# Edge pass of a graph attention layer: the weighting reads the exponents from PSUM, and the steps on that bank wait for it

## The chip, the cores and the metric

The kernel runs on one core of a Trainium2 chip. The metric is the device time of one launch in microseconds (us). Engines are named as the profile names them: PE (matmul), PEld (weight load of the same engine), DVE (vector), ACT (scalar), POOL (general purpose, here it issues the gathers) and SP (issues the other DMAs). Each engine takes its instructions in program order. They meet only through semaphores: a wait names a semaphore and a count, and an instruction adds to a semaphore when it is done.

## The reference, cut to what matters

The whole program is a layer norm, a graph attention branch, a linear attention branch, and a mixture of experts. Only the graph attention's pass over 100,000 edges, sorted by target node `dst`, is touched. It has 8 heads of 32 numbers:

```python
h = (x @ W.T).reshape(n, H, D)
alpha = einsum(h[src], a_src) + einsum(h[dst], a_dst) + sum(relu(edge_attr @ edge_W.T + edge_b) * h[dst], -1)
alpha = where(alpha >= 0, alpha, 0.2 * alpha)
ex = exp(alpha - segment_max(alpha, dst)[dst])
attn = ex / segment_sum(ex, dst)[dst]
out = segment_sum(h[src] * attn[..., None], dst)
```

The kernel sums `h[src] * ex` and `ex` itself in one go (a row has 33 columns per head, the last a 1), and divides later.

## The kernel before, in words

Edges are worked in visits of 128 edges (one edge per partition). A batch is 16 visits, that is 8 pairs, or four quarters of 4 visits. There are 55 batches. Their code stands in loops whose body holds three batches (three buffer sets); 17 such bodies run, with four batches outside the loop. The three batches of a body are called here, in order, kind C (the first after the loop's jump back), kind A and kind B (the last before the jump). There are 16 jumps back.

Three batches are in work at the same time, one stage apart. During batch n an engine does, quarter by quarter, parts of three stages:

- new, batch n: PE encodes the edge attributes (`encode`, L820) and fetches target rows by a one-hot matmul (`fetch`, L833); ACT applies relu (`encoded`, L755, tile `enc`); DVE multiplies (`multiply`, L914, tile `prod`) and reduces (L919) to the logits `alpha`.
- met, batch n-1: the logits are turned by PE (L851), DVE scans for each target's running maximum (L956, L958), PE meets the ends of visits (L855), DVE finishes the maximum and writes `shifted` (L965 to L974). ACT then does `exponents`: the exponents `ex_t` (L775), and two one-column steps, `rise` (L776) and `fade` (L778). PE turns `ex_t` back to one edge per partition (L863, `ps_ex`), after a small matmul that reads `best` (L860, one column of `ps_ends`).
- old, batch n-2: DVE weights the gathered rows with the exponents (`weigh`, L927, one instruction of 128x1056 per quarter), ACT makes the one-hot matrix of the targets (`distances` L763, `hot_rows` L770, tile `onehot_f`), PE sums by target (`collect`, L845, 8 instructions a quarter in the trace), and DVE adds the sums to the accumulator (`accumulate`, L937).

`ps_alpha`, `ps_ex`, `ps_ends` and `ps_fade` are four column ranges of one PSUM bank, which the profile calls `ps_misc`. Before the change ACT copies `ps_ex` to SBUF at the end of the batch (`turned_back`, L783, tile `ex`), and the weighting one batch later reads the copy.

The order on each engine is the order of the code. In the fourth quarter of a batch it is, on ACT: relu of pair 6, `ex_t`, `rise`, `fade`, two distances, relu of pair 7, two distances, `hot_rows`, the copy. On DVE: the weighting of the fourth quarter, product of pair 6, an accumulation, product of pair 7, an accumulation, two small steps (L977, L979), a reduction, the one-hot of the next batch (L905), and then the next batch's first weighting and product. On PE: encode and fetch of pairs 6 and 7, the two small steps on `ps_misc` (L860, L863), the collects of the fourth quarter, and then encode and fetch of the next batch.

Of the kernel before, what the change touches and what calls it, by code (L numbers as in the profile page):

```python
# [21 lines left out]
ALU = mybir.AluOpType  # L22
# [3 lines left out]
P = 128  # L26
N, C = 6250, 256
E = 100000
H, D = 8, 32
HW = D + 1  # L30
# [17 lines left out]
VB = 2 * PB  # L48
# [25 lines left out]
def allocators(nc, ctx):  # L74
    def sb(name, shape, dt=F32):
        return ctx.enter_context(nc.sbuf_tensor(name, shape, dt))

    def ps(name, shape, dt=F32):
        return ctx.enter_context(nc.psum_tensor(name, shape, dt))

    used = []

    def sem(name):
        used.append(nc.alloc_semaphore(name))
        return used[-1]

    def give_back():

        if used:
            nc.clear_and_free_semaphores(used)  # L90
            nc.all_engine_barrier()

    ctx.callback(give_back)
    return sb, ps, sem
# [533 lines left out]
def edge_pass(nc, k):  # L628


    with ExitStack() as ctx:
        sb, ps, sem = allocators(nc, ctx)
# [8 lines left out]
        enc = sb("enc", [P, 2, 2, ROW])  # L641
        prod = sb("prod", [P, 8, ROW])
        alpha = sb("alpha", [P, 3, VB, H])
        ex = sb("ex", [P, 3, VB, H])
        weighted = sb("weighted", [P, 8, ROW])
        away = sb("away", [P, 4, P])
        onehot_f = sb("onehot_f", [P, 8, P])
# [15 lines left out]
        ps_alpha, ps_ex, ps_ends, ps_fade = ps_misc[:, 0:P], ps_misc[:, P:2 * P], ps_misc[:, 2 * P:2 * P + 2 * VB + 2], ps_misc[:, 304:304 + H]  # L663
# [8 lines left out]
        onehot_ready, prod_done, reduced = sem("onehot_ready"), sem("prod_done"), sem("reduced")  # L672
        logits_step, logits_ready, turned, best_step, ends_ready, ends_met = (
            sem("logits_step"), sem("logits_ready"), sem("logits_turned"), sem("best_step"), sem("ends_ready"), sem("ends_met"))
        shifted_ready, rise_ready, exp_ready, fade_ready, ex_turned, ex_ready = (
            sem("shifted_ready"), sem("rise_ready"), sem("p_exp_ready"), sem("fade_ready"), sem("ex_turned"), sem("ex_ready"))
        sel_ready, fade_met, faded = sem("sel_ready"), sem("fade_met"), sem("faded")
        weighted_ready, away_ready, onehot_f_ready, summed, added = (
            sem("weighted_ready"), sem("away_ready"), sem("onehot_f_ready"), sem("summed"), sem("added"))
# [59 lines left out]
        @block.scalar  # L739
        def _(act):  # L740
            act.sem_inc(hd_done, 4)
            act.sem_inc(enc_taken, 1)
            act.sem_inc(prod_done, 2)
            act.sem_inc(reduced, 2)
            act.sem_inc(shifted_ready, 3)
            act.sem_inc(faded, 1)
            act.sem_inc(ex_ready, 1)
            act.sem_inc(weighted_ready, 12)
            act.sem_inc(summed, 4)

            def encoded(n, p):
                w = n * PB + p
                act.wait_ge(enc_done, w + 1)
                act.wait_ge(prod_done, w + 1)
                nc.scalar.activation(enc[:, p % 2].rearrange("p v (h d) -> p v h d", d=HW)[:, :, :, 0:D],  # L755
                                     ps_enc[:, :, :].rearrange("p v (h d) -> p v h d", d=D), ACT.Relu).then_inc(enc_taken, 1)

            def distances(n, q, pair):
                for b in range(2):
                    v = 2 * pair + b  # L760
                    if b == 0 and pair == 0:
                        act.wait_ge(onehot_f_ready, n * 4 + (q + 1))
                    nc.scalar.activation(away[:, v, :], k.iota_row[:, :], ACT.Abs, scale=-1.0,  # L763
                                         bias=k.local_col[:, bass.ds(n * VB + (4 * q + v), 1)]).then_inc(away_ready, 1)

            def hot_rows(n, q):
                act.wait_ge(away_ready, n * VB + (4 * q + 4))
                act.wait_ge(summed, n * PB + (2 * q + 2))
                a = 4 * (q % 2)
                nc.scalar.activation(onehot_f[:, a:a + 4, :], away[:, :, :], ACT.Relu, scale=-1.0, bias=1.0).then_inc(onehot_f_ready, 1)  # L770

            def exponents(m):
                act.wait_ge(shifted_ready, m + 4)
                act.wait_ge(ex_turned, m + 1)
                nc.scalar.activation(ex_t[:, :], shifted[:, :], ACT.Exp).then_inc(exp_ready, 1)  # L775
                nc.scalar.activation(rise[:, :], ps_ends[:, 1:2], ACT.Relu, scale=-1.0, bias=best[:, 0:1]).then_inc(rise_ready, 1)  # L776
                act.wait_ge(rise_ready, m + 1)
                nc.scalar.activation(fade[:, :], rise[:, :], ACT.Exp, scale=-1.0).then_inc(fade_ready, 1)  # L778

            def turned_back(m, s):  # L780
                act.wait_ge(ex_turned, m + 2)
                act.wait_ge(weighted_ready, m * 4 + 4)
                nc.scalar.copy(ex[:, s].rearrange("p v h -> p (v h)"), ps_ex[:, :]).then_inc(ex_ready, 1)  # L783

            def batch(n, j, new, met, old):
                for q in range(4):
                    for pair in range(2):
                        if new:
                            encoded(n, 2 * q + pair)
                        if met and q == 3 and pair == 0:  # L790
                            exponents(n - 1)
                        if old:
                            distances(n - 2, q, pair)
                    if old:
                        hot_rows(n - 2, q)
                if met:
                    turned_back(n - 1, (j + 2) % 3)

            act.sem_inc(ex_turned, 1)
            act.sem_inc(onehot_f_ready, 1)  # L800
            batch(0, 0, True, False, False)
            batch(1, 1, True, True, False)
            batch(2, 2, True, True, True)
            with act.Fori(0, TURNS) as it:
                for j in range(3):
                    batch(it * 3 + (3 + j), j, True, True, True)
            batch(NBATCH - 1, 0, True, True, True)
            batch(NBATCH, 1, False, True, True)
            batch(NBATCH + 1, 2, False, False, True)

        @block.tensor
        def _(pe):
# [35 lines left out]
            def turn_logits(m, s):  # L848
                pe.wait_ge(logits_ready, m + 1)
                pe.wait_ge(shifted_ready, m + 3)  # L850
                nc.tensor.transpose(ps_alpha[:, :], alpha[:, s].rearrange("p v h -> p (v h)"), k.ident[:, :]).then_inc(turned, 1)  # L851

            def meet_ends(m):
                pe.wait_ge(ends_ready, m + 1)
                nc.tensor.matmul(ps_ends[:, 2:2 * VB + 2], k.same_h[:, :], ends[:, :, :].rearrange("p v t -> p (v t)"),  # L855
                                 start=True, stop=True).then_inc(ends_met, 1)

            def turn_back(m):
                pe.wait_ge(rise_ready, m + 1)
                nc.tensor.matmul(ps_ends[:, 1:2], k.last_visit[:, :], best[:, P - 1:P], start=True, stop=True)  # L860
                pe.wait_ge(exp_ready, m + 1)
                pe.wait_ge(ex_ready, m + 1)
                nc.tensor.transpose(ps_ex[:, :], ex_t[:, :], k.ident[:, :]).then_inc(ex_turned, 1)  # L863

            def meet_fades(m):
                pe.wait_ge(sel_ready, m + 1)
                pe.wait_ge(faded, m + 1)
                pe.wait_ge(ex_ready, m + 2)
                nc.tensor.matmul(ps_fade[:, :], row_sel[:, :], fade_by_h[:, :], start=True, stop=True).then_inc(fade_met, 1)

            def batch(n, j, new, met, old):
# [28 lines left out]
        def _(dve):  # L900
# [20 lines left out]

            def weigh(m, q, s):
                if q == 0:
                    dve.wait_ge(ex_ready, m + 2)
                dve.wait_ge(summed, m * PB + (2 * q + 2))
                b = 4 * (q % 2)
                nc.vector.tensor_tensor(weighted[:, b:b + 4, :].rearrange("p v (h d) -> p v h d", d=HW),  # L927
                                        rows[s][:, 4 * q:4 * q + 4, 0:ROW].rearrange("p v (h d) -> p v h d", d=HW),
                                        ex[:, s, 4 * q:4 * q + 4, :].unsqueeze(3).to_broadcast([P, 4, H, HW]), ALU.mult).then_inc(weighted_ready, 1)

            def accumulate(m, p, tile):
                dve.wait_ge(summed, m * PB + (p + 5))
# [1080 lines left out]
```

## Time and profile before

| | us |
|---|---|
| median of 3 runs | 2895.06 (2886.08 to 2897.09) |
| the profiled execution's own time | 2896.13 |
| its span in the profile | 2894.4 |
| stretch of the edge pass looked at | 500 to 1780 |
| whole span: PE, DVE, ACT, POOL busy | 2050.4, 1861.5, 1198.5, 1314.7 |

The profile shows one execution. Busy time is the time in which an engine has an instruction in work. In the timeline, a row gives the start, the duration, the engine and line, what is written and read, and, in brackets, how long the engine had been idle before it and what ended that idle time. The edge pass takes up roughly 1300 of the 2894 us.

### The profile page before, as it was taken

To read this page: it belongs to the slowest core of one execution; us is meant where nothing else is said; L and a number is where in the kernel's file an instruction comes from. 1 tells how busy PE (TensorE), PEld (TensorE's weight loads), DVE (VectorE), ACT (ScalarE), POOL (GpSimd) and SP (SyncE) were. 2 spreads that over 40 slices of the span, in tenths; PEclk is the share of its full clock that TensorE was granted. 3 is DMA by queue.
4 is the path that set the end of the run, shared out by engine and by line. 5 is a ranking of instruction groups with operands and counts; after the bars stand their busy time and mean duration, and the time that the engine had idled before them with its cause. 6 is when DMAs were issued, how large, how long until landed. Compare 5 with 4: busy or idle time off the path is not lost. (4 is left out here: it accounts for less than half of the span.)

```text
span 2894.4 us, 57278 instructions
## 1 busy us (share of the span) xinstructions
PE 2050.4 (71%) x12411; PEld 1696.8 (59%) x12412; DVE 1861.5 (64%) x4137; ACT 1198.5 (41%) x3065; POOL 1314.7 (45%) x1309
## 2 busy tenths in 40 slices
PE   0294704777777777777777775443499999999995
PEld 0263502555555555555555554443499999999994
DVE  4678587988889988989988988641133333333331
ACT  0163542555555555545555554112233333333331
POOL 3021006777777777777777775017422222122221
PEclk9597957999999999999999998556699999999997
DMA  6236426766666666666666664327422222222223
GB/s 176 83 141 171 122 74 189 194 190 186 191 194 191 195 191 192 193 183 194 195 192 192 192 195 136 106 98 252 164 37 37 37 35 36 35 37 37 37 35 102
DMA packets 259038, 393.23 MB, mean 136 GB/s; under 512 B 44366, under 2 KB 207289, under 8 KB 258679
## 3 DMA queue, kind: packets, MB, share of 16 engines
q1 hardware_dynamic: 189659, 227.31, 26.5%
q0 software_dynamic: 62912, 158.45, 22.3%
q10 hardware_dynamic: 6348, 6.40, 0.7%
q14 instruction: 108, 0.88, 0.1%
q8 instruction: 11, 0.18, 0.0%
HBM read 315.93 MB, written 82.50 MB: 138 GB/s over the span
## 5 line engine op out<-in xcount | busy, mean ns | idle before, releaser
L731 POOL DMA_INDIRECT rows<-h_rows,row_idx x880 | 958.4, 1089 | 311.0 <-issue 264.9
L845 PE MATMUL ps_sum<-weighted,onehot_f 128*128 128x264 f32 x1760 | 495.9, 429 | 329.1 <-ACT onehot_f L770 252.4
L845 PEld LDWEIGHTS ps_sum<-weighted,onehot_f 128*128 128x128 f32 x1760 | 343.0, 205 | 417.8 <-DVE acc L937 251.7
L755 ACT ACTIVATE enc<-ps_enc 128x512 f32<-128x512 f32 x440 | 261.5, 594 | 643.7 <-PE ps_enc L820 625.4
L1762 POOL DMA_INDIRECT node_out<-e_out,node_row x105 | 163.1, 1553 | 628.7 <-ACT e_out L1837 619.0
L833 PE MATMUL ps_hd<-hd,onehot 128*128 128x264 bf16 x2640 | 382.0, 282 | 25.7 <-DVE prod L914 12.0
L1793 PE MATMUL e_ps_ht<-e_rows_t,w_now 128*128 128x128 f32 x3360 | 394.1, 276 | 0.0
L1793 PEld LDWEIGHTS e_ps_ht<-e_rows_t,w_now 128*128 128x128 f32 x3360 | 385.1, 193 | 0.3 <-ACT e_rows_t L1829 0.3
L1803 PE MATMUL e_ps_y<-w_t,hidden_t 128*128 x1680 | 379.9, 379 | 0.0
L1899 DVE TENSOR_SCALAR hidden_t<-e_ps_ht,b_cols 128x128 f32<-128x128 f32 x420 | 118.4, 344 | 401.1 <-PE e_ps_ht L1793 400.9
L1803 PEld LDWEIGHTS e_ps_y<-w_t,hidden_t 128*128 128x128 f32 x1680 | 311.0, 190 | 39.3
L914 DVE TENSOR_TENSOR prod<-enc,ps_hd 128x528 f32<-128x528 f32 x440 | 306.5, 698 | 42.8 <-PE ps_hd L833 36.5
L927 DVE TENSOR_TENSOR weighted<-rows,ex 128x1056 f32<-128x1056 f32 x220 | 274.7, 1249 | 57.0 <-issue 56.9
L833 PEld LDWEIGHTS ps_hd<-hd,onehot 128*128 128x128 bf16 x2640 | 262.8, 100 | 76.4 <-issue 25.7
L763 ACT ACTIVATE away<-iota_row,local_col 128x128 f32<-128x128 f32 x880 | 299.7, 391 | 0.2
L919 DVE TENSOR_REDUCE alpha<-prod 128x32 f32<-128x1056 f32 x220 | 273.6, 1244 | 0.1
L820 PE MATMUL ps_enc<-enc_w,ea_t 128*128 128x256 bf16 x880 | 176.3, 283 | 89.3 <-DMA ea_t<-ea_part_rows 86.3
L1837 ACT ACTIVATE e_out<-e_ps_y,row_weight 128x256 f32<-128x256 f32 x105 | 49.7, 473 | 377.2 <-PE e_ps_y L1803 377.2
L937 DVE TENSOR_TENSOR acc<-acc,ps_sum 128x264 f32 x440 | 185.4, 421 | 4.6 <-PE ps_sum L845 2.2
L820 PEld LDWEIGHTS ps_enc<-enc_w,ea_t 128*128 128x128 bf16 x880 | 74.3, 102 | 182.9 <-DMA ea_t<-ea_part_rows 86.7
L770 ACT ACTIVATE onehot_f<-away 128x512 f32<-128x512 f32 x220 | 138.5, 630 | 19.3 <-PE ps_sum L845 0.7
L1904 DVE COPY w_now<-w_t 128x1024 f32 x106 | 73.6, 694 | 106.3 <-issue 105.5
(350 smaller groups left out, 2441.8 us busy)
## 6 DMA issues: line engine op xcount, KB each, us to landing
hd<-hd_part_rows SPq DMA_DIRECT2D x440, 198.0 KB
loc_row<-local_rows SPq DMA_DIRECT2D x110, 256.0 KB
w_in<-in_W SPq DMA_DIRECT2D x16, 1024.0 KB
rows<-h_rows,row_idx POOLq DMA_INDIRECT x880
list_rows<-zero_rows SPq DMA_DIRECT2D x53, 260.0 KB, 7.5
e_rows<-list_rows SPq DMA_DIRECT2D x106, 130.0 KB
hd_part_rows<-h_parts SPq DMA_DIRECT2D x49, 198.0 KB, 2.0
h_rows<-h_row SPq DMA_DIRECT2D x49, 136.0 KB, 1.7
```

What stands on the lines that cost most here:

```text
L731: pool.indirect_dma_start(rows[s][:, v, :], None, k.h_rows[:, :], bass.IndirectOffsetOnAxis(ap=src_idx[s][:, v:v + 1], axis=0)).then_inc(r ...
L755: nc.scalar.activation(enc[:, p % 2].rearrange("p v (h d) -> p v h d", d=HW)[:, :, :, 0:D], ps_enc[:, :, :].rearrange("p v (h d) -> p v h ...
L763: nc.scalar.activation(away[:, v, :], k.iota_row[:, :], ACT.Abs, scale=-1.0, bias=k.local_col[:, bass.ds(n * VB + (4 * q + v), 1)]).then_i ...
L820: last = nc.tensor.matmul(ps_enc[:, v, :], ea_t[half][:, c:c + P], k.enc_w[:, :], start=True, stop=True)
L833: last = nc.tensor.matmul(ps_hd[:, 2 * (p % 2) + v, 0:ROW], onehot[half][:, c:c + P], hd[p % 4][:, i * ROW:(i + 1) * ROW], start=i == 0, s ...
L845: last = nc.tensor.matmul(ps_sum[p % 2][:, 0:ROW], onehot_f[:, b, :], weighted[:, b, :], start=v == 0, stop=v == 1)
L914: nc.vector.tensor_tensor(prod[:, b:b + 2, :], enc[:, p % 2], ps_hd[:, 2 * (p % 2):2 * (p % 2) + 2, 0:ROW], ALU.mult).then_inc(prod_done, 1)
L919: nc.vector.tensor_reduce(alpha[:, s, 4 * q:4 * q + 4, :].rearrange("p v h -> p (v h)"), heads(prod[:, b:b + 4, :].rearrange("p v c -> p ( ...
L927: nc.vector.tensor_tensor(weighted[:, b:b + 4, :].rearrange("p v (h d) -> p v h d", d=HW), rows[s][:, 4 * q:4 * q + 4, 0:ROW].rearrange("p ...
L937: nc.vector.tensor_tensor(k.acc[:, at, :], k.acc[:, at, :], ps_sum[p % 2][:, 0:ROW], ALU.add).then_inc(added, 1)
L1793: last = nc.tensor.matmul(ps_ht[n][:, m * P:(m + 1) * P], w1[s][:, 2 * a + n, m * P:(m + 1) * P], rows_t[s][:, a * P:(a + 1) * P], start=a ...
L1803: last = nc.tensor.matmul(ps_y[s][:, 0:C], hidden_t[s][:, m, :], k.w2_t[:, bass.ds(e * 4 + m // 2, 1), (m % 2) * C:(m % 2 + 1) * C], start ...
```

## The change

The SBUF tile `ex`, the copy into it (`turned_back`) and its semaphore `ex_ready` go. The weighting reads `ps_ex` in PSUM. The weighting's first quarter waits for the turn itself (`ex_turned`). As the bank is now read by DVE during the four weightings of a batch, each step of PE or ACT on that bank waits until the weighting that stands in the same quarter is done: `meet_fades` for the first quarter's, `turn_logits` for the second's, `meet_ends` for the third's, and `rise` on ACT for the fourth's. `turn_back` on PE follows `rise`.

```diff
@@ exponents (ACT)
                 nc.scalar.activation(ex_t[:, :], shifted[:, :], ACT.Exp).then_inc(exp_ready, 1)
+                act.wait_ge(weighted_ready, m * 4 + 12)
                 nc.scalar.activation(rise[:, :], ps_ends[:, 1:2], ACT.Relu, scale=-1.0, bias=best[:, 0:1]).then_inc(rise_ready, 1)
...
-            def turned_back(m, s):
-                act.wait_ge(ex_turned, m + 2)
-                act.wait_ge(weighted_ready, m * 4 + 4)
-                nc.scalar.copy(ex[:, s].rearrange("p v h -> p (v h)"), ps_ex[:, :]).then_inc(ex_ready, 1)
...
@@ turn_logits, meet_ends, turn_back, meet_fades (PE)
                 pe.wait_ge(shifted_ready, m + 3)
+                pe.wait_ge(weighted_ready, m * 4 + 10)
...
                 pe.wait_ge(ends_ready, m + 1)
+                pe.wait_ge(weighted_ready, m * 4 + 11)
...
                 pe.wait_ge(exp_ready, m + 1)
-                pe.wait_ge(ex_ready, m + 1)
...
                 pe.wait_ge(faded, m + 1)
-                pe.wait_ge(ex_ready, m + 2)
+                pe.wait_ge(weighted_ready, m * 4 + 13)
...
@@ weigh (DVE)
                 if q == 0:
-                    dve.wait_ge(ex_ready, m + 2)
+                    dve.wait_ge(ex_turned, m + 2)
...
-                                        ex[:, s, 4 * q:4 * q + 4, :].unsqueeze(3).to_broadcast([P, 4, H, HW]), ALU.mult).then_inc(weighted_ready, 1)
+                                        ps_ex[:, 4 * q * H:(4 * q + 4) * H].rearrange("p (v h) -> p v h", h=H).unsqueeze(3).to_broadcast([P, 4, H, HW]), ALU.mult).then_inc(weighted_ready, 1)
```

`weighted_ready` starts at 12 and each weighting adds 1, so the count m * 4 + 12, for m = n - 1, is reached by the fourth weighting of batch n - 2, the one that stands in the same quarter.

## Rows read from the trace of the kernel before

**Rows 1.** Windows, 500 to 1780: busy time (and count) by engine, TensorE clock, DMA

```profile
500.00:1780.00 1280.00, 945.13 (x5536) 718.65 (x5534) 1148.89 (x2088) 660.75 (x1720) 933.25 (x895) 0.95 0.67 189
```

**Rows 2.** Waits, 500 to 1780: engine, line, waited for; us, times, longest

```profile
DVE weighted L927 <- issue: 56.9, 17, 4.3
...
POOL row_idx L724 <- DVE weighted L927: 33.0, 18, 2.8
DVE prod L914 <- PE ps_hd L833: 32.3, 33, 2.0
```

**Rows 3.** Timeline of ACT, fourth quarter of a batch of kind A

```profile
1210.80 0.25 ACT L776 ACTIVATE rise<-ps_misc,best 128x1 f32<-128x1 f32 x1
...
1213.07 0.63 ACT L770 ACTIVATE onehot_f<-away 128x512 f32<-128x512 f32 x1
...
1217.81 0.60 ACT L755 ACTIVATE enc<-ps_enc 128x512 f32<-128x512 f32 x1 [3.96 <-PE ps_enc L820]
```

**Rows 4.** Timeline of DVE, the same stretch

```profile
1210.78 1.25 DVE L927 TENSOR_TENSOR weighted<-rows,ex 128x1056 f32<-128x1056 f32 x1
...
1218.58 0.70 DVE L914 TENSOR_TENSOR prod<-enc,ps_hd 128x528 f32<-128x528 f32 x1 [1.59 <-PE ps_hd L833]
```

**Rows 5.** Timeline of PE, the same stretch, then the same place at 1360

```profile
1213.83 3.73 PE L845 MATMUL ps_sum<-weighted,onehot_f 128*128 128x264 f32 x8 [1.71 <-ACT onehot_f L770]
...
1360.90 2.04 PE L845 MATMUL ps_sum<-weighted,onehot_f 128*128 128x264 f32 x8 [1.71 <-ACT onehot_f L770]
```

**Rows 6.** Windows: the slow collects, then a fast group of them; columns as Rows 1

```profile
1213.80:1217.20 3.40, 3.37 (x8) 2.53 (x9) 3.19 (x6) 0.05 (x1) 2.17 (x4) 0.53 0.78 226
...
1237.20:1239.10 1.90, 1.90 (x9) 1.55 (x10) 1.90 (x6) 0.09 (x1) 1.07 (x3) 1.00 0.69 240
```

**Rows 7.** Timeline of DVE, the batch of kind A that begins at 1357.86

```profile
1357.86 1.25 DVE L927 TENSOR_TENSOR weighted<-rows,ex 128x1056 f32<-128x1056 f32 x1
...
1364.11 0.70 DVE L914 TENSOR_TENSOR prod<-enc,ps_hd 128x528 f32<-128x528 f32 x1
```

**Rows 8.** Timelines of a batch of kind C: ACT, DVE, PE

```profile
1188.43 0.25 ACT L776 ACTIVATE rise<-ps_misc,best 128x1 f32<-128x1 f32 x1
...
1187.70 1.25 DVE L927 TENSOR_TENSOR weighted<-rows,ex 128x1056 f32<-128x1056 f32 x1
...
1190.17 0.70 DVE L914 TENSOR_TENSOR prod<-enc,ps_hd 128x528 f32<-128x528 f32 x1 [0.27 <-ACT enc L755]
...
1194.59 0.70 DVE L914 TENSOR_TENSOR prod<-enc,ps_hd 128x528 f32<-128x528 f32 x1 [0.32 <-PE ps_hd L833]
...
1191.53 2.04 PE L845 MATMUL ps_sum<-weighted,onehot_f 128*128 128x264 f32 x8 [1.79 <-ACT onehot_f L770]
```

**Rows 9.** Timelines of a batch of kind B: DVE, PE

```profile
1236.53 0.70 DVE L914 TENSOR_TENSOR prod<-enc,ps_hd 128x528 f32<-128x528 f32 x1
...
1243.20 1.26 DVE L927 TENSOR_TENSOR weighted<-rows,ex 128x1056 f32<-128x1056 f32 x1 [3.74 <-issue]
...
1245.46 3.89 PE L845 MATMUL ps_sum<-weighted,onehot_f 128*128 128x264 f32 x8 [3.92 <-DVE acc L937]
```

**Rows 10.** Timeline: DVE hands to ACT with nothing else between

```profile
1775.93 0.29 DVE L974 TENSOR_TENSOR shifted_sb<-ps_misc,best 128x128 f32<-128x128 f32 x1
...
1776.26 0.31 ACT L775 ACTIVATE ex_t<-shifted_sb 128x128 f32<-128x128 f32 x1 [6.56 <-DVE shifted_sb L974]
```

**Rows 11.** Instructions by line: count, min/median/max ns, first and last start

```profile
L927 DVE TENSOR_TENSOR weighted<-rows,ex x220: 1237/1248/1260, 497.1 to 1786.9; 128x1056 f32<-128x1056 f32 x110
L783 ACT COPY ex<-ps_misc x55: 246/247/265, 494.0 to 1778.7; 128x128 f32<-128x128 f32 x55
...
L974 DVE TENSOR_TENSOR shifted_sb<-ps_misc,best x55: 291/291/293, 492.6 to 1775.9; 128x128 f32<-128x128 f32 x55
...
L948 DVE TENSOR_TENSOR alpha<-alpha,rows x55: 279/281/347, 484.6 to 1768.2; 128x128 f32<-128x128 f32 x55
...
L914 DVE TENSOR_TENSOR prod<-enc,ps_hd x423: 687/697/706, 500.5 to 1762.6; 128x528 f32<-128x528 f32 x141
```

More of the change, by code:

```diff
@@ L643, in edge_pass @@
         alpha = sb("alpha", [P, 3, VB, H])
-        ex = sb("ex", [P, 3, VB, H])
         weighted = sb("weighted", [P, 8, ROW])
@@ L674, in edge_pass @@
             sem("logits_step"), sem("logits_ready"), sem("logits_turned"), sem("best_step"), sem("ends_ready"), sem("ends_met"))
-        shifted_ready, rise_ready, exp_ready, fade_ready, ex_turned, ex_ready = (
-            sem("shifted_ready"), sem("rise_ready"), sem("p_exp_ready"), sem("fade_ready"), sem("ex_turned"), sem("ex_ready"))
+        shifted_ready, rise_ready, exp_ready, fade_ready, ex_turned = (
+            sem("shifted_ready"), sem("rise_ready"), sem("p_exp_ready"), sem("fade_ready"), sem("ex_turned"))
         sel_ready, fade_met, faded = sem("sel_ready"), sem("fade_met"), sem("faded")
@@ L746, in _ @@
             act.sem_inc(faded, 1)
-            act.sem_inc(ex_ready, 1)
             act.sem_inc(weighted_ready, 12)
@@ L795, in batch @@
                         hot_rows(n - 2, q)
-                if met:
-                    turned_back(n - 1, (j + 2) % 3)
             act.sem_inc(ex_turned, 1)
```

## The prediction

> **What bounds the kernel now.** I read the windows first: in the edge pass DVE is busy for 1148.9 of 1280 us, PE for 945.1, POOL for 933.3, ACT for 660.8 [rows 1]. So DVE has 131 us idle. Then the waits [rows 2]: 56.9 us of that come at 17 places before the weighting, and end by "issue", which no other engine releases; 32.3 us are waits of the product L914 for PE's fetch. POOL is close to its limit too, but it waits for the weighting (33.0 us at 18 places), so it follows DVE. ACT has time, but not at every moment.
>
> Then the timelines around the fourth quarter. They repeat in three kinds, one for each batch in the loop's body (A is the second, B the third, C the first). I count time from T, the start of the fourth weighting.
>
> - Kind A (T = 1210.78, T = 1357.86): `rise` starts at T+0.02, `onehot_f` at T+2.29, the collects at T+3.05 [rows 3 to 5]. PE had been idle for 1.71 us before them. The next batch's first product starts at T+7.80 in one, waiting 1.59 us for PE, and at T+6.25 in the other, without a wait [rows 4, 7]. The difference is the collects: 3.73 us against 2.04 [rows 5]. The granted clock in the slow one was 0.53, near the level of 1.2 GHz, and 1.00 (2.4 GHz) in a fast one [rows 6]. Of the 16 batches of kind A after a jump, 12 have collects at the low clock like the first of these, 4 like the other.
> - Kind C, the first after the loop's jump (T = 1187.70): PE and ACT are late, `rise` starts at T+0.73, the collects at T+3.83 after an idle time of 1.79 us, and the next first product at T+6.89, after waiting 0.32 us for PE [rows 8]. Only 2 of 16 have collects at the low clock.
> - Kind B, the last before the jump (T = 1234.41): DVE has the 3.74 us of "issue" before its next weighting, PE waits for DVE, not the other way [rows 9]. There are 16 such jumps.
>
> So the engine that sets the end is DVE, except at the start of each batch of kinds A and C, where the chain is fourth weighting, ACT, collects, fetch, product. A delay on either is a delay of the whole, since DVE has no other idle time to make it up.
>
> **The change part by part.** *The copy.* It removes 55 copies of 0.247 us, 13.6 us of ACT [rows 11]. I count nothing: the copy stands behind `onehot_f`, and ACT's next instruction then waits 3.96 us for PE's encoding [rows 3]. The other end is the full 13.6 us.
>
> *The operand in PSUM.* L974 reads PSUM and takes 291 ns, L948 is the same operation and size with both operands in SBUF and takes 281 [rows 11]. So +10 ns for each of 220 weightings, of which three quarters stand where DVE is the bound: 1.7 us. From the other side, nothing. The Trainium skill (Perfetto Trace Analysis, "Optimizing Scalar/DVE Operations") puts DVE's access overhead at about 60 ns on SBUF and 125 ns on PSUM; by that, 65 ns for each of 165 weightings would be about 11 us instead.
>
> *The three new waits of PE.* `meet_fades`, `turn_logits` and `meet_ends` each stand just ahead of a collect that waits for the same weighting anyway. Only the small matmul itself can move, by its 0.3 us at most, and its reader on DVE stands 1.5 us and more behind. After a jump `meet_fades` moves behind the first weighting, but so does the collect (it waited 3.92 us for an accumulation that comes later still [rows 9]). I count nothing; the high end is 0.3 us for each batch after a jump, 5 us.
>
> *The wait on ACT before `rise`.* This is the term. Before, `rise` started at T-0.1 to T+0.7. Now it waits for the weighting's end: T+1.25, plus a handoff of 0.04 us (L974 ends at 1776.22, L775 starts at 1776.26 [rows 10]): T+1.30. In ACT's queue behind it stand `fade`, four distances, the relu of pair 7 and `onehot_f`. They have no slack: DVE needs that relu for pair 7's product, and PE needs `onehot_f` for the collects. From `rise` to the collects it takes 3.03 us in kind A and 3.10 in kind C [rows 3, 5, 8]. So the collects start at T+4.33 and T+4.40, where they were at T+3.05 and T+3.83. From collects to the next first product: 3.06 us if fast (1191.53 to 1194.59 [rows 8]), 4.75 if slow (1213.83 to 1218.58 [rows 4, 5]).
>
> By kind:
> 1. Kind A: fast, T+7.39 against T+6.25, +1.14 us. Slow, T+9.08 against 7.80, +1.28. How often the clock is low I leave as it is, and take +1.14.
> 2. Kind C: fast, T+7.46 against 6.89, +0.57. But PE's idle time ahead of the collects grows: from 1.7 us to about 3.0, with only 0.45 us of small matmuls in it. At 15 of the 16 jumps PE had been idle for 3.4 to 4.5 us and all the collects behind took 3.0 to 3.9 us, like those in [rows 9]; after 1.71 us in kind A, 12 of 16 are at the low clock. I take 12 of 16 for kind C too, where it is 2 now: 10/16 of 1.69 us (4.75 - 3.06), +1.06. Together +1.63.
> 3. Kind B: the collects are late as well, but hidden under the jump. What is left is DVE's own wait for pair 7's relu. In kind C that product starts 1.74 us after `rise` [rows 8]; so now T+3.04, against T+2.12 [rows 9]. That is +0.92. If the jump's stall hid this as well, it would be 0, and the sum 15 us less.
>
> Sum: 16 x (1.14 + 1.63 + 0.92) = 59.0 us. Seven more batches (the first body and the four outside the loop), partly without new work, at 0.8 each, an estimate between kinds C and A: 5.6. The operand: 1.7. Together 66.3 us. The profiled execution took 2896.1 us (span 2894.4), so 2962.4; by the median of the runs, which lies 1.1 below, 2961.
>
> A word on the clock. The rows show it at 0.53 for collects that follow an idle PE [rows 6]. The Trainium skill (TensorE: Matmul & The Clock Gate, "HAM oscillation — how this bites in real kernels") says that repeated idle gaps put TensorE back to half rate each time round a loop; by that rule every collect after the longer gap would run at the low clock, which is the third rival, and the trace agrees for the jumps.
>
> **The rivals.**
> 1. The clock stays as it is. For it: kind C has idle times of 1.79 us and is fast 14 times of 16, so the length alone does not decide. Then 16 x (1.14 + 0.57 + 0.92) + 7.3 = 49 us, 2944.
> 2. The clock does better than now, as the collects fall otherwise: all collects of A and C at the full clock. Then A is 12/16 of 1.69 cheaper (-0.13), C 0.36: 16 x (0.92 + 0.36 - 0.13) + 7.3 = 26 us, 2921. Against it: the idle time gets longer.
> 3. Every collect of A and C is at the low clock: A 1.14 + 4/16 x 1.69 = 1.56, C 0.57 + 14/16 x 1.69 = 2.05: 16 x (1.56 + 2.05 + 0.92) + 7.3 = 80 us, 2975; with the dearer waits of PE (5 us) 2980.
> 4. Not slower. The copy's 13.6 us count in full, and the delay of `rise` costs nothing: that would need pair 7's relu and `onehot_f` to have slack. It decides at 1.3 us of slack on that chain. Against it: the product of pair 7 already waited 0.27 us for the relu where `rise` was at T+0.73 [rows 8], and the collects wait for `onehot_f` in all kinds. Time: 2881 if all came true, 2895 if only the two cancel.
> 5. The operand in PSUM is dear where it is spread over 33 columns. By rows, the whole fixed part of such an instruction is the most it could add again: 528 more columns cost 1248 - 697 = 551 ns, so it is 697 - 551 = 146 ns [rows 11]. As a mechanism of this kernel it lengthens DVE's run between two stalls: 165 x 0.146 = 24 us at most on top of the forecast, 2985. Against it: 10 ns in L974, and L914, with one operand in PSUM, fits the same line. The Trainium skill's figure named above lies between the two.
>
> **How the numbers follow.** Chances: forecast 0.39 (2961, itself 2953 to 2969); rival 1 0.23; rival 3 0.18; rival 2 0.09; rival 5 0.05; rival 4 0.06. The range goes from 2924, just above rival 2, to 2986, which takes in rival 3 with the dearer waits of PE and a little over. A measurement of this kernel can tell about 0.5% (14 us) from no change. All cases but rival 4 are slower by more: slower 0.94, same 0.04, faster 0.02.
>
> **What would show it.** In the profile after: `rise` starts 1.3 us after the fourth weighting starts in every batch, and its idle time is put down to L927; the collects of the fourth quarter start at T+4.3 to T+4.4; the product of pair 7 waits for `enc` in every batch; the waits of L914 for PE's fetch grow from 32 us to some 80 to 100; POOL's wait for the weighting grows as well; the weighting takes 1258 ns or less; the granted clock of the stretch falls below 0.95. It would be wrong if `rise` came at T+1.3 and the next batch's first product still stood at T+6.3, or if the weighting took much longer than 1.31 us.

## The result, and the profile after

The changed kernel takes 2972.3 us (median of 4 runs, 2968.3 to 2975.0) against 2895.3 before: a ratio of 1.0271, 95% interval 1.0247 to 1.0296, or 77 us more. The forecast was 2961 with a range of 2924 to 2986. The profiled execution has a span of 2966.5 us against 2894.4, 72 us more.

Nearly all of that lies in the edge pass: its last fourth weighting starts at 1846.3 us, where it started at 1776.1. Its windows in the changed kernel, with the columns of [rows 1] (us, then busy time and count of PE, PEld, DVE, ACT, POOL, then TensorE's clock, DMA share and GB/s); the first window lies over collects of one fourth quarter:

```profile
1172.90:1176.50 3.60, 3.58 (x8) 2.67 (x9) 2.76 (x4) 0.00 (x0) 2.69 (x4) 0.50 0.69 209
500.00:1780.00 1280.00, 962.66 (x5273) 703.86 (x5271) 1090.63 (x1974) 622.76 (x1567) 783.88 (x859) 0.92 0.63 182
```

In the same 1280 us DVE is busy for 1091 us where it was 1149 [rows 1]: it waits more. The granted clock of the stretch falls from 0.95 to 0.92. In the collects it is 0.50, which is the level of 1.2 GHz.

The waits of the changed kernel, 500 to 1840 us: engine and line, what they waited for, us in total, times, longest. L920 is the weighting, L907 the product, L837 the collects, L775 `rise`, L753 the relu.

```profile
POOL row_idx L723 <- DVE weighted L920: 214.0, 52, 5.3
...
DVE prod L907 <- PE ps_hd L825: 68.7, 37, 3.0
ACT rise L775 <- DVE weighted L920: 65.5, 53, 1.5
...
DVE prod L907 <- ACT enc L753: 44.0, 53, 0.8
...
DVE weighted L920 <- PE ps_sum L837: 31.9, 11, 3.2
...
PEld ps_misc L849 <- DVE weighted L920: 14.0, 47, 0.5
```

ACT's new wait is there in every batch, and so are its two followers on DVE: the product waits for the relu (44.0 us, 53 times) and for PE's fetch (68.7 us, where it was 32.3 [rows 2]). POOL, which waited 33.0 us for the weighting, now waits 214 us: the pass is longer, and POOL's own work has become shorter, as shown further down, without any gain in time.

A batch of kind A in the timelines of the changed kernel (start, us, engine and line, idle before). ACT, then DVE, then PE:

```profile
1168.38 0.30 ACT L773 ACTIVATE ex_t<-shifted_sb 128x128 f32<-128x128 f32 x1
1169.82 0.26 ACT L775 ACTIVATE rise<-ps_misc,best 128x1 f32<-128x1 f32 x1 [1.14 <-DVE weighted L920]
...
1172.16 0.63 ACT L768 ACTIVATE onehot_f<-away 128x512 f32<-128x512 f32 x1
...
1168.54 1.24 DVE L920 TENSOR_TENSOR weighted<-rows,ps_misc 128x1056 f32<-128x1056 f32 x1
...
1171.56 0.70 DVE L907 TENSOR_TENSOR prod<-enc,ps_hd 128x528 f32<-128x528 f32 x1 [0.83 <-ACT enc L753]
...
1178.67 0.70 DVE L907 TENSOR_TENSOR prod<-enc,ps_hd 128x528 f32<-128x528 f32 x1 [3.02 <-PE ps_hd L825]
...
1170.13 0.38 PE L854 MATMUL ps_misc<-best,last_visit 128*128 128x1 f32 x2 [0.53 <-ACT rise L775]
1170.37 0.31 PE L856 MATMUL ps_misc<-ident,ex_t 128*128 128x128 f32 x1
1172.92 3.88 PE L837 MATMUL ps_sum<-weighted,onehot_f 128*128 128x264 f32 x8 [2.24 <-ACT onehot_f L768]
1176.59 0.64 PE L812 MATMUL ps_enc<-enc_w,ea_t 128*128 128x256 bf16 x2
1177.02 1.53 PE L825 MATMUL ps_hd<-hd,onehot 128*128 128x264 bf16 x6
```

With T = 1168.54: `rise` at T+1.28, `onehot_f` at T+3.62, the collects at T+4.38, the next first product at T+10.13. The last lines show what the forecast did not have. The encode and the fetch behind the collects take 0.64 and 1.53 us. At the full clock they take 0.38 and 0.84. So the low clock lasted past the collects, to the end of the fetch. In the kernel before, the way from low collects to the first product was never longer than 4.75 us in kinds A and C; here it is 5.75.

I read the same offsets from the timelines for all batches behind the first body, 16 of each kind (15 for the last). Means in us; a collect counts as "low" where the next encode starts over 2.2 us after it:

| | first product, kind C | kind A | kind B | from there to the next T, three kinds together | one body | low: C, A |
|---|---|---|---|---|---|---|
| before | T+7.09 | T+7.38 | T+9.72 | 47.90 | 72.1 | 2, 12 |
| changed | T+8.95 | T+9.01 | T+10.16 | 47.83 | 75.9 | 13, 11 |

The body is about 3.9 us longer, 62 us for 16 of them. The other 10 us of the span lie in the seven other batches. From the first product to the next T nothing changed (47.9 and 47.8 us): the whole cost lies between the fourth weighting and the next batch's first product.

The low clock also changed its place around the jump. Before, the collects of kind B's fourth quarter were low in none of the 16 batches, and the first collects behind the jump in all 16. In the changed kernel it is the other way round: 16 of 16 and none. PE is idle for 2.08 us ahead of the former, where it was 1.55, and for 0.6 to 1.3 us ahead of the latter, where it was 2.9 to 4.5.

### The profile page after: what moved, and what is told of

Same layout as the page of the kernel before. It is cut to its first block and busy times, and to the rows that moved or that the text cites. A ratio compares the mean times of both kernels' runs of the same rounds, so it can differ in the third digit from the quotient of the medians.

```text
span 2966.5 us, 57269 instructions
## 1 busy us (share of the span) xinstructions
PE 2122.3 (72%) x12411; PEld 1722.7 (58%) x12412; DVE 1864.3 (63%) x4137; ACT 1199.3 (40%) x3010; POOL 1195.6 (40%) x1309
## 5 line engine op out<-in xcount | busy, mean ns | idle before, releaser
L730 POOL DMA_INDIRECT rows<-h_rows,row_idx x880 | 842.0, 957 | 311.2 <-issue 265.1
L837 PE MATMUL ps_sum<-weighted,onehot_f 128*128 128x264 f32 x1760 | 527.4, 450 | 293.3 <-ACT onehot_f L768 277.7
L837 PEld LDWEIGHTS ps_sum<-weighted,onehot_f 128*128 128x128 f32 x1760 | 360.9, 216 | 389.6 <-DVE acc L930 207.5
L753 ACT ACTIVATE enc<-ps_enc 128x512 f32<-128x512 f32 x440 | 261.7, 595 | 649.8 <-PE ps_enc L812 634.4
L825 PE MATMUL ps_hd<-hd,onehot 128*128 128x264 bf16 x2640 | 389.7, 286 | 19.8 <-DVE prod L907 12.0
L907 DVE TENSOR_TENSOR prod<-enc,ps_hd 128x528 f32<-128x528 f32 x440 | 306.4, 697 | 118.9 <-PE ps_hd L825 73.5
L920 DVE TENSOR_TENSOR weighted<-rows,ps_misc 128x1056 f32<-128x1056 f32 x220 | 273.9, 1245 | 48.6 <-PE ps_sum L837 31.9
L912 DVE TENSOR_REDUCE alpha<-prod 128x32 f32<-128x1056 f32 x220 | 273.7, 1244 | 0.1
L812 PE MATMUL ps_enc<-enc_w,ea_t 128*128 128x256 bf16 x880 | 182.9, 292 | 89.9 <-DMA ea_t<-ea_part_rows 86.5
```

What stands on the lines that cost most here:

```text
L730: pool.indirect_dma_start(rows[s][:, v, :], None, k.h_rows[:, :], bass.IndirectOffsetOnAxis(ap=src_idx[s][:, v:v + 1], axis=0)).then_inc(r ...
L812: last = nc.tensor.matmul(ps_enc[:, v, :], ea_t[half][:, c:c + P], k.enc_w[:, :], start=True, stop=True)
L825: last = nc.tensor.matmul(ps_hd[:, 2 * (p % 2) + v, 0:ROW], onehot[half][:, c:c + P], hd[p % 4][:, i * ROW:(i + 1) * ROW], start=i == 0, s ...
L837: last = nc.tensor.matmul(ps_sum[p % 2][:, 0:ROW], onehot_f[:, b, :], weighted[:, b, :], start=v == 0, stop=v == 1)
L907: nc.vector.tensor_tensor(prod[:, b:b + 2, :], enc[:, p % 2], ps_hd[:, 2 * (p % 2):2 * (p % 2) + 2, 0:ROW], ALU.mult).then_inc(prod_done, 1)
L912: nc.vector.tensor_reduce(alpha[:, s, 4 * q:4 * q + 4, :].rearrange("p v h -> p (v h)"), heads(prod[:, b:b + 4, :].rearrange("p v c -> p ( ...
```

## The experiments

**One wait alone.** The kernel before, with the line that makes `rise` wait:

```diff
@@ exponents (ACT), kernel before
+                act.wait_ge(weighted_ready, m * 4 + 12)
                 nc.scalar.activation(rise[:, :], ps_ends[:, 1:2], ACT.Relu, ...)
```

> The kernel before, with its copy to SBUF and its weighting from SBUF, and only the wait of ACT for the fourth weighting ahead of `rise` added. Theory (the cost is this one wait, through `onehot_f`, the collects and the next batch's first product): `rise` at T+1.28, collects at T+4.2 to 4.4, and nearly the whole of the change's cost: 2965 to 2975 us against 2895 before and 2972 with the whole change. Rival (the operand in PSUM or the other waits carry a good part): 2910 to 2950.

Measured: 2977.4 us, ratio 1.0295 (1.0274 to 1.0316). That is 2 us above the expected range, and the one wait costs all of it. The 5 us more than in the changed kernel lie within what the two intervals leave open. Its waits, 500 to 1780 us, show the same three rows as above:

```profile
DVE prod L915 <- PE ps_hd L834: 72.9, 37, 3.3
ACT rise L777 <- DVE weighted L928: 61.4, 50, 1.4
...
DVE prod L915 <- ACT enc L755: 39.2, 50, 0.8
```

**The other waits alone.** The kernel before, with the three waits of PE:

```diff
@@ turn_logits, meet_ends, meet_fades (PE), kernel before
+                pe.wait_ge(weighted_ready, m * 4 + 10)
...
+                pe.wait_ge(weighted_ready, m * 4 + 11)
...
+                pe.wait_ge(weighted_ready, m * 4 + 13)
```

> The kernel before with only the three new waits of PE added (ahead of the turn of the logits, of the meeting of the ends and of the fades); the copy and the weighting from SBUF stay. Theory: each stands in front of a collect that waits for the same weighting anyway, so 2893 to 2901 us. Rival (the small matmuls come late and DVE's scans wait for them, or the clock falls more often): 2905 to 2920.

Measured: 2896.6 us, ratio 1.0013 (0.9995 to 1.003). By that they cost nothing that can be told from no change.

**The wait kept, what stands behind it changed.** The changed kernel with `rise` and `fade`, and their wait, behind the relu of pair 7:

```diff
@@ exponents (ACT), changed kernel; a call of rises(n - 1) stands behind encoded(n, 7)
                 nc.scalar.activation(ex_t[:, :], shifted[:, :], ACT.Exp).then_inc(exp_ready, 1)
+
+            def rises(m):
                 act.wait_ge(weighted_ready, m * 4 + 12)
                 nc.scalar.activation(rise[:, :], ps_ends[:, 1:2], ACT.Relu, ...)
```

> The changed kernel with `rise` and `fade`, and the wait ahead of them, moved behind the relu of pair 7 on ACT. Theory: the relu and the first distances no longer stand behind the wait; `onehot_f` starts near T+2.4 to T+2.6 in kinds A and B instead of T+3.6, the product of pair 7 waits for no relu, and the time falls to 2895 to 2915 us. Rival (the cost lies in the weighting from PSUM or in PE's waits): it stays above 2950.

Measured: 2897.2 us, ratio 1.0012 (0.9997 to 1.0026). All of the weightings read PSUM here, and all waits stand, yet the time is that of the kernel before. So neither the operand nor the waits as such cost anything; what costs is that the relu, the distances and `onehot_f` stood behind one of them. How the collects run can be read in PE's timeline, a batch of kind A with T = 1138.40:

```profile
1141.65 3.69 PE L841 MATMUL ps_sum<-weighted,onehot_f 128*128 128x264 f32 x8 [1.10 <-DVE acc L934]
```

The collects start at T+3.25, close to [rows 5], but all 16 of kind A are at the low clock, and the next first product is at T+7.99 in the mean. In kind C it is at T+6.64, and 1 of 16 is low.

**How much of it is the clock.** The changed kernel with PE kept at work in its idle time, by turning the exponents 9 times into the same place instead of once:

```diff
@@ turn_back (PE), changed kernel
+                for _ in range(8):
+                    nc.tensor.transpose(ps_ex[:, :], ex_t[:, :], k.ident[:, :])
                 nc.tensor.transpose(ps_ex[:, :], ex_t[:, :], k.ident[:, :]).then_inc(ex_turned, 1)
```

> The changed kernel with the turn of the exponents done 9 times instead of once, so that PE works through most of its idle time between `rise` and the collects; nothing else changes and no wait moves. Theory of the clock (about 45 of the 77 us are collects and fetches at the low clock behind the longer idle time): the granted clock rises above 0.95, collects of kinds A and C all take 2.0 us, and the next first product stands at T+7.45 in both; 2972 - 16 x (1.5 + 1.56) = about 2923 us. Rival (the clock plays no part, the delay of the chain is all): 2965 to 2980.

Measured: 2930.2 us, ratio 1.0138 (1.0121 to 1.0154). 42 of the 77 us are gone. PE's timeline, then DVE's next first product, of a batch of kind A with T = 1227.78:

```profile
1229.61 1.07 PE L857 MATMUL ps_misc<-ident,ex_t 128*128 128x128 f32 x8
...
1232.16 2.04 PE L837 MATMUL ps_sum<-weighted,onehot_f 128*128 128x264 f32 x8 [1.36 <-ACT onehot_f L768]
...
1235.22 0.70 DVE L909 TENSOR_TENSOR prod<-enc,ps_hd 128x528 f32<-128x528 f32 x1 [0.32 <-PE ps_hd L825]
```

The collects start at T+4.38 as without the turns, but take 2.04 us, and the product stands at T+7.44. Only 2 of kind C and 3 of kind A are still low. They take some 8 us off the gain that was expected, and the time is not 2923. The windows say the same: the granted clock is 0.96, the third column from the end.

```profile
500.00:1780.00 1280.00, 984.66 (x5848) 737.18 (x5846) 1124.82 (x2032) 641.12 (x1617) 805.17 (x887) 0.96 0.67 187
```

So PE's clock gives back 42 us here. That is not yet its part in the 77 us of the change, since the kernel before may pay for the clock too. The next experiment looks there.

**The same for the kernel before.** If idle time before the collects lowers the clock, the kernel before pays for it too, in 12 of 16 batches of kind A. Here 6 and 10 extra turns:

```diff
@@ turn_back (PE), kernel before; in the second kernel range(10)
+                for _ in range(6):
+                    nc.tensor.transpose(ps_ex[:, :], ex_t[:, :], k.ident[:, :])
```

> The kernel before with the turn of the exponents done 7 times instead of once, which fills about 0.8 us of the 1.7 us in which PE is idle ahead of the fourth quarter's collects. Theory of the clock: kind A's collects, of which 12 of 16 run at the low clock, take 2.0 us, and its next first product stands at T+6.25; 16 x 1.13 = 18 us and up to 3 in kind C are won: 2893 - 20 = about 2873 us. Rival (the clock is set by something else than this idle time): 2888 to 2898.

> The same with 11 turns, which fill about 1.35 of the 1.7 us. Theory: as with 7 turns, 2873 us, if these already do; further turns bring little, and where a turn falls in a stretch at the low clock they delay the collects by up to 1 us. Rival: the idle time has to be filled almost wholly, so that this one is at 2873 and the one with 7 turns at 2885 or more.

Measured: 2886.9 us (ratio 0.9965, 0.9953 to 0.9977) and 2884.1 us (0.9969, 0.995 to 0.9988). In both no collect of kinds A and C is low any more, and the first products stand at T+6.25 (kind A) and T+6.88 (kind C), where the full clock puts them. Six turns are enough for that. But only 9 to 12 of the 20 us come out. With six turns kinds A and C give back 1.34 us a body. Kind B loses about 1.0: its first product moves from T+9.72 to T+10.07, and the way from there to the next T grows from 15.94 to 16.58 us. In DVE's timeline the second part is a wait of a product for PE's fetch, behind the jump, where PE is at the low clock:

```profile
662.80 1.26 DVE L929 TENSOR_TENSOR weighted<-rows,ex 128x1056 f32<-128x1056 f32 x1 [3.68 <-issue]
670.72 0.70 DVE L916 TENSOR_TENSOR prod<-enc,ps_hd 128x528 f32<-128x528 f32 x1 [0.77 <-PE ps_hd L833]
```

This gives the clock's part in the change. With extra turns in both kernels, the change costs 2930.2 - 2886.9 = 43 us instead of 77, so some 34 us of the 77 are the clock, an estimate, as not all collects reach the full clock. The first products give nearly the same: at the full clock they stand at T+7.45 in kinds A and C of the changed kernel, against T+6.25 and T+6.88 before. So 1.20, 0.57 and, in kind B, 0.44 us are the later start itself, 35 us in 16 bodies, and the 27 us left of the 62 are the clock.

**The idle time of PE behind the jump.** The kernel with 6 extra turns, and in addition 16 extra small matmuls in the first batch after each jump:

```diff
@@ meet_fades (PE), called with more = 16 where j == 0, else 0
+                for _ in range(more):
+                    nc.tensor.matmul(ps_fade[:, :], row_sel[:, :], fade_by_h[:, :], start=True, stop=True)
```

> The kernel before with 7 turns (2887 us), and in the first batch after each jump of the loop the small matmul of the fades done 17 times instead of once, which fills part of PE's 3.5 to 4.5 us of idle time ahead of the first collects. Kinds A and C gained 21 us by their first products there, but only 9 us came out, as kind B grew by 1.0 us a body, 0.6 of it behind the first product, where PE works at the low clock after the jump. Theory (the low clock behind the jump takes the gain back): first collects at 2.0 us, kind B back at 25.6 to 26.0, 2875 to 2880 us. Rival (the jump's stall on DVE is longer for another reason): 2884 to 2888.

Measured: 2889.3 us, ratio 0.9992 (0.9976 to 1.0008). The gain did not come. PE's timeline at a jump, the small matmuls, the collects (in two rows that overlap), and the encode and fetch behind them:

```profile
1235.26 3.63 PE L872 MATMUL ps_misc<-fade_by_h,row_sel 128*128 128x8 f32 x32
1238.75 0.37 PE L873 MATMUL ps_misc<-fade_by_h,row_sel 128*128 128x8 f32 x2
1239.45 0.71 PE L845 MATMUL ps_sum<-weighted,onehot_f 128*128 128x264 f32 x2 [0.33 <-DVE acc L941]
...
1239.78 2.48 PE L845 MATMUL ps_sum<-weighted,onehot_f 128*128 128x264 f32 x7
1242.05 0.63 PE L820 MATMUL ps_enc<-enc_w,ea_t 128*128 128x256 bf16 x2
1242.48 1.52 PE L833 MATMUL ps_hd<-hd,onehot 128*128 128x264 bf16 x6
```

The idle time is filled but for 0.33 us, but the encode and the fetch behind still run at the low clock (0.63 and 1.52 us, against 0.38 and 0.84). The way behind the first product stays at 16.48 us in the mean.

The mean hides two cases. Behind 8 of 15 jumps the fetch ends more than 4.8 us after the first collects start: a product then waits 0.8 to 1.3 us for it, and the way is 16.7 to 17.5 us. Behind the 7 others no product waits for a fetch, and the way is 15.7 to 15.9 us. The kernel before and the other versions with extra turns split the same way, with 16.3 us or more against at most 15.9: in 2 of 15 jumps of the kernel before the fetch ends that late, in 15 of 15 with six extra turns. So the low clock behind the jump is what makes the way longer there, the 0.64 us above. The small matmuls did not remove it, and behind 8 of 16 jumps they still ran when the collects used to start: these came 2.55 to 3.56 us after the first weighting, where it is 2.27 without them. What makes DVE's idle time at the jump longer, the other 0.35 us, stays open.

**Whether the removed copy was worth anything.** The changed kernel with a copy from SBUF to SBUF in the copy's old place:

```diff
@@ batch (ACT), changed kernel, behind the four quarters
+                if met:
+                    nc.scalar.copy(spare[:, :], k.ident[:, :])
```

> The changed kernel with a copy of 128x128 from SBUF to SBUF added on ACT where the copy out of PSUM stood before; its result is used by nothing. It tests whether the removed copy was worth anything, since the kernel before with the one wait added took 2977 us and the changed kernel 2972. Theory (a copy of 0.25 us behind `onehot_f` lies in ACT's wait for PE): 2970 to 2974 us. Rival (it is worth the 5 us): 2976 to 2979.

Measured: 2971.1 us, ratio 1.0256 (1.0233 to 1.028). The copy's time on ACT is worth nothing there.

**A version that beats both.** The changed kernel with `rise`, `fade` and the wait moved one step further, directly ahead of `onehot_f`, and 6 extra turns:

```diff
@@ batch (ACT), changed kernel; rises as above
                             distances(n - 2, q, pair)
+                    if met and q == 3:
+                        rises(n - 1)
                     if old:
                         hot_rows(n - 2, q)
```

> The changed kernel with `rise`, `fade` and the wait moved behind the last distances of the fourth quarter, directly ahead of `onehot_f`, and the turn of the exponents done 7 times. Theory: the fourth weighting is done by then (T+1.3 against about T+1.8), so nothing waits, `onehot_f` starts at T+2.3 as before, and with the clock kept up the time is that of the kernel before with 7 turns, 2870 to 2880 us. Rival (the turns now come later, the 1 us of idle time ahead of them is not filled, and the clock falls anyway): 2890 to 2900.

Measured: 2867.2 us, ratio 0.9901 (0.9881 to 0.9922), 28 us below the kernel before, and 3 us below the range expected. ACT, DVE and PE in a batch of kind A with T = 846.85:

```profile
848.53 0.25 ACT L777 ACTIVATE rise<-ps_misc,best 128x1 f32<-128x1 f32 x1
848.81 0.20 ACT L779 ACTIVATE fade<-rise 128x1 f32<-128x1 f32 x1
848.97 0.63 ACT L768 ACTIVATE onehot_f<-away 128x512 f32<-128x512 f32 x1
...
846.85 1.24 DVE L926 TENSOR_TENSOR weighted<-rows,ps_misc 128x1056 f32<-128x1056 f32 x1
...
853.12 0.70 DVE L913 TENSOR_TENSOR prod<-enc,ps_hd 128x528 f32<-128x528 f32 x1
...
849.07 0.85 PE L861 MATMUL ps_misc<-ident,ex_t 128*128 128x128 f32 x6
```

`rise` starts at T+1.68 with no idle time before it, since the weighting ended at T+1.24. `onehot_f` is at T+2.12, a little earlier than in [rows 3], and the next first product at T+6.27 without a wait.

Two more kernels take one part each away from it: the extra turns, and the change itself (the kernel before, with its copy and its weighting from SBUF, and `rise` and `fade` moved, which need no wait there, and with the 6 extra turns).

> The changed kernel with `rise`, `fade` and the wait moved directly ahead of `onehot_f`, and one turn of the exponents as in the changed kernel. It takes the 7 turns away from the version that took 2867 us. Theory (both parts are needed): the chain is as short as there, but the clock falls behind PE's idle time again, as with `rise` behind the relu (2897 us); 2885 to 2895 us. Rival (the shorter chain alone is the gain): 2867 to 2872.

> The kernel before, with its copy and its weighting from SBUF, and with `rise` and `fade` moved directly ahead of `onehot_f` and the turn of the exponents done 7 times. Theory (reading PSUM is worth nothing where nothing waits; the copy lies in ACT's wait for PE): the same as the version without the copy, 2866 to 2871 us. Rival (the removed copy is worth something once the chain is short, since the next first weighting waits for it): 2873 to 2885.

Measured: 2876.2 us without the extra turns (ratio 0.994, 0.9923 to 0.9958), and 2881.1 us with the copy and the weighting from SBUF (0.996, 0.9944 to 0.9975). In both the expected theory missed. Without the turns I had looked for 2885 to 2895, and the rival for 2867 to 2872: the change and the move together are worth 18 us, and the turns 9 more. With only one turn, 7 of 16 collects of kind A are low, instead of the 12 before. The two small matmuls of PE now fall later into its idle time, which may be the reason; it was not tested. With the copy I had looked for the same time as without. It is 14 us more, in the rival's range. So of the 20 us between the kernel before with six extra turns (2886.9) and the best version (2867.2), the move is worth 6 and the change 14.

The change is worth something here, but this run does not say which of its parts: the copy, the operand in PSUM or PE's waits. By the offsets, kinds A and C are nearly the same with both (T+6.25 and T+6.67 with the copy, T+6.29 and T+6.61 without). The difference is in kind B: the first product at T+9.89 against T+9.42, and 16.55 against 16.08 us from there to the next T. The second half of it is PE's clock behind the jump: the fetch ends more than 4.8 us after the first collects start in 12 of 15 jumps with the copy, in 4 of 15 without, and only there the way is 16.3 us or more.

## Why the prediction was right, and where it was not

The time lies in the range, and its mechanism is shown: one wait by itself costs all, and moving what stood behind it gives all back. By its steps:

- *The copy at nothing, PE's three waits at nothing.* Both shown, by the dummy copy (2971.1 us) and by the waits alone (2896.6 us). It holds for this kernel with its long chain; with the chain shortened, the version with the whole change is 14 us faster than the one without it.
- *The operand in PSUM at +10 ns, 1.7 us.* Too much: the weighting takes 1244 ns in the median, where it was 1248 [rows 11]. Rival 5 and the Trainium skill's figure for DVE's access overhead (Perfetto Trace Analysis, "Optimizing Scalar/DVE Operations") are not what the trace shows where the other operand stays in SBUF; the measurement decides.
- *`rise` at T+1.30, the collects at T+4.33 and T+4.40.* T+1.28, T+4.38 and T+4.38 (kinds A and C).
- *Kind C, +1.63 us.* +1.86. The step about the clock held: 13 of 16 are low, where 12 were taken. In 3 of the 13 the way from the collects to the first product is 5.7 us, where 4.75 were taken.
- *Kind A, +1.14 us.* This term was mis-sized: +1.63. The share of low ones stayed (11 of 16, was 12), as taken. By the prediction's own prices, 1.14 for 4 batches and 1.28 for 12, it should have been 1.25. And a low collect was priced as in the rows of before, 4.75 us from the collects to the first product. In 7 of the 16 the low clock lasted through the encode and the fetch, as in the timeline shown, and this way takes 5.75 us (T+4.38 to T+10.13).
- *Kind B, +0.92 us.* Mis-sized the other way: +0.44 at the first product. DVE's idle time at the jump shrank from 3.5 us to 3.0 in the mean, so the jump hid about half of DVE's delay. The prediction had named the case that it hid all, with 15 us less.
- *The seven other batches, 5.6 us.* About 10.

16 x (1.63 + 1.86 + 0.44 - 0.07) + 10 = 72 us, the difference of the spans. That the forecast's 66.3 came so close to it is in part luck: kind A is 8 us dearer than forecast and kind B 8 us cheaper.

Of the rivals, 1 (the clock stays as it is) fell: kind C went from 2 low ones to 13. Rival 3 (all low) has kind A nearer than the forecast (1.56 us), and kind C about as near (2.05), but for the wrong reason: 24 of the 32 batches are low and not all, and some of the low ones are dearer. Rival 4 needed slack on the chain; there was none. The granted clock fell as said, from 0.95 to 0.92, and the wait for PE's fetch from 32 to 69 us in the waits list, less than the 80 to 100 named; the wait for the relu stands there with 44 us, where it was 4.

What ends DVE's idle time at the jump, which the profile puts to "issue" or, in 11 places, to the collects, was not settled.

## What to carry to other kernels

A wait costs what stands behind it in its engine's queue, not what it guards: here it guarded a step of 0.25 us that nobody needed yet, and put the relu and the one-hot matrix behind it. Before adding one, look along the queue for an instruction nobody waits for, and put the guarded step behind those that are waited for; at T+1.7 the same wait was free. And when PE is made to wait, count what it does at the low clock afterwards as well: here that was 27 to 34 of the 77 us.

## What the runs showed of the hardware

**Gathers and the weighting's operands.** POOL's gather instruction took 1094 ns in the mean before and 957 after, though nothing on POOL was changed. POOL's timeline before, and the same in the changed kernel:

```profile
1204.27 0.95 POOL L731 DMA_INDIRECT rows<-h_rows,row_idx  x1 [0.30 <-issue]
1205.52 1.59 POOL L731 DMA_INDIRECT rows<-h_rows,row_idx  x1 [0.30 <-issue]
...
1211.16 1.68 POOL L731 DMA_INDIRECT rows<-h_rows,row_idx  x1 [0.30 <-issue]
```

```profile
1170.03 0.20 POOL L723 COPY row_idx<-src_col 128x16 uint32 x1 [4.01 <-DVE weighted L920]
1171.15 0.97 POOL L730 DMA_INDIRECT rows<-h_rows,row_idx  x1 [0.92 <-POOL row_idx L723]
1172.43 0.95 POOL L730 DMA_INDIRECT rows<-h_rows,row_idx  x1 [0.30 <-issue]
```

From 520 to 1700 us of the kernel before, 160 of 785 gathers take over 1.2 us (1.65 in the mean), and each of them lies over a weighting (1205.05 and 1210.78 are the starts of two). It matters which starts first: of 174 gathers that start while a weighting runs, 155 are long, and these end 2.05 to 2.09 us after the weighting's start; of 157 that start ahead of one and lie over it, 5 are. The weighting keeps its 1.25 us either way. In the changed kernel, where the weighting has one operand in PSUM, none of 748 is long. Products, which also read one operand in PSUM, and reductions lie over gathers without making them long. The Trainium skill (SBUF — State Buffer, "SBUF: two separate sides") says that a DVE operation with two SBUF inputs and a GpSimd operation that reads SBUF exclude each other on a shared port pair. These rows agree for the gather that starts second; that a gather which starts first holds up the weighting they do not show. So the change did free POOL of about 0.14 us per gather, some 120 us for 880 gathers. In the changed kernel this went into POOL's wait for the weighting. Whether it has a part in the 14 us by which the best version beats the one with the copy was not tested; about half of these lie in PE's clock behind the jump, as shown above.

**The clock.** In the kernel before with six extra turns, the turns took 0.85 us of the 1.7 us in which PE had been idle, and none of the 32 groups of collects behind them in kinds A and C was low (14 had been). Filling the time ahead of a group of collects did not always do it: in the timeline at the jump above, PE was at work from 1235.3 to 1239.1 us, up to 1238.8 at a granted clock of 1.00, and then the clock was 0.71 over the collects (1239.8 to 1242.0) and 0.50, the level of 1.2 GHz, over the encode and fetch (1242.1 to 1244.0).
